# The decayed state of a chunked scan, made by VectorE in place of GpSimd

### What is the reference?

```
def step(h, ins):                 # h: batch, 48 heads, 128 states, 64 channels
    x_t, B_t, C_t, dt_t = ins
    dA = jnp.exp(A * dt_t)[..., None, None]
    h = dA * h + B_t[..., :, None] * x_t[..., None, :]
    y_t = jnp.einsum('bhnp,bhn->bhp', h, C_t) + D_param[None, :, None] * x_t
    return (h, y_t)
```

### What was edited?

`h_dec` is computed by VectorE, right behind `c_dec` and `h_next` in the slot before the one that uses it, in the same order of chunks. GpSimd's program loses the operation and its waits for the decay row, `h_next` and `c_dec`. The load of the next decay row waits on the same semaphore as before (`hdec_done`), which VectorE now counts up.

```
@@ VectorE
                         dve.tensor_tensor(h_next[:, :, :], h_dec[:, :, :],
                                           p_s[:, 0:GC].rearrange("p (h c) -> p h c", h=GH), ALU.add
                                           ).then_inc(h_done, 1)
+                if s >= -1 and exists(g, s + 1) and (s + 1) % CHUNKS < CHUNKS - 1:
+                    i_next, q_next = (s + 1) // CHUNKS, (s + 1) % CHUNKS
+                    if q_next == 0 and i_next % BATCH == 0:
+                        wait(dve, h_in, 1, g, i_next // BATCH + 1, 16)
+                    wait(dve, h_done, 12, g, state_count(i_next, q_next) - 1)
+                    dve.tensor_tensor(h_dec[:, :, :], (h_next if q_next else h_first)[:, :, :],
+                                      e_of(g, s + 1)[:, :, P - 1:P].to_broadcast([P, GH, HEAD]), ALU.mult
+                                      ).then_inc(hdec_done, 1)
@@ GpSimd
-                if s >= -1 and exists(g, s + 1):
-                    i, q = (s + 1) // CHUNKS, (s + 1) % CHUNKS
-                    at = slice(((s + 1) % SLOTS) * P, ((s + 1) % SLOTS + 1) * P)
-                    wait_e(pool, g, s + 1)
-                    if q < CHUNKS - 1:
-                        if q == 0:
-                            state = h_first
-                            if i % BATCH == 0:
-                                wait(pool, h_in, 1, g, i // BATCH + 1, 16)
-                        else:
-                            state = h_next
-                        wait(pool, h_done, 12, g, state_count(i, q) - 1)
-                        if q == 0:
-                            wait(pool, cdec_done, 16, g, s + 2)
-                        pool.tensor_tensor(h_dec[:, :, :], state[:, :, :],
-                                           e_of(g, s + 1)[:, :, P - 1:P].to_broadcast([P, GH, HEAD]), ALU.mult
-                                           ).then_inc(hdec_done, 1)
```

### What does the profiler show before the change?

One profiled execution on the slowest core, in us unless ns is written; L12 is line 12 of the kernel. 1 busy time (PEld: TensorE's weight loads), 2 busy tenths in 40 slices (PEclk: granted clock), 3 DMA queues, 4 the chain that ended last, 5 costly groups with the idle time before them and its releaser, 6 DMA issues. The chain is left out here.

```text
span 1580.7 us, 29601 instructions
## 1 busy us (share of the span) xinstructions
PE 1447.8 (92%) x8726; PEld 1050.5 (66%) x8726; DVE 1295.1 (82%) x2800; ACT 1184.2 (75%) x2904; POOL 582.4 (37%) x669
## 2 busy tenths in 40 slices
PE   6765799999999999999999999999999996598997
PEld 2553677777777777777777777777777774244443
DVE  7433698898988988888888889889889887798886
ACT  2444998788788788887887887877878874477886
POOL 6330223333333333333333333333333334784442
PEclk9986999999999999999999999999999997799999
DMA  4136653444343443444344344343443427100000
GB/s 140 40 91 232 206 170 118 122 120 128 112 136 118 125 121 125 120 122 129 110 131 120 126 126 113 126 123 118 124 125 117 128 88 267 76 15 21 20 20 34
DMA packets 101078, 181.92 MB, mean 115 GB/s; under 512 B 16080, under 2 KB 25296, under 8 KB 99216
## 3 DMA queue, kind: packets, MB, share of 16 engines
q1 hardware_dynamic: 99648, 175.94, 35.7%
q0 software_dynamic: 1280, 4.20, 0.9%
HBM read 164.50 MB, written 15.60 MB: 114 GB/s over the span
## 5 line engine op out<-in xcount | busy, mean ns | idle before, releaser
L870 PE MATMUL p_proj<-x_hi,wi_hi 128*128 128x512 f32 x768 | 237.8, 431 | 30.6 <-DVE conv L1244 17.2
L1015 ACT ACTIVATE m_t<-cum_row,cum_col 128x128 f32<-128x128 f32 x764 | 242.9, 391 | 15.4 <-DMA cum_row<-cum_scratch 8.4
L1335 POOL TENSOR_TENSOR g_lo<-gate,g_hi 128x256 fp32r<-128x256 f32 x192 | 146.7, 764 | 220.6 <-issue 126.4
L1240 DVE SCALAR_TENSOR_TENSOR conv<-p_proj,half,conv 128x511 f32<-128x511 f32 (+2 forms) x288 | 214.7, 746 | 6.8
L870 PE MATMUL p_proj<-x_lo,wi_hi 128*128 128x512 f32 x768 | 209.6, 395 | 0.0
L870 PE MATMUL p_proj<-x_hi,wi_lo 128*128 128x512 f32 x768 | 208.2, 393 | 0.0
L870 PEld LDWEIGHTS p_proj<-x_hi,wi_hi 128*128 128x128 f32 x768 | 138.5, 190 | 71.2 <-DVE conv L1244 24.0
L1351 POOL TENSOR_TENSOR h_dec<-h_next,e_row 128x256 f32<-128x256 f32 x95 | 84.1, 885 | 275.8 <-DVE h_next L1291 275.8
L1284 DVE TENSOR_TENSOR c_dec<-e_row,c_t 128x512 f32<-128x512 f32 x190 | 131.4, 692 | 63.4 <-DMA e_row<-ecum_scratch 62.8
L1330 POOL TENSOR_TENSOR y_acc<-y_acc,sq 128x256 f32<-128x256 f32 x178 | 131.7, 740 | 107.9 <-ACT sq L1040 101.0
L870 PEld LDWEIGHTS p_proj<-x_lo,wi_hi 128*128 128x128 f32 x768 | 145.3, 189 | 34.0
(11 more groups left out here) (212 smaller groups left out, 2950.8 us busy)
## 6 DMA issues: line engine op xcount, KB each, us to landing
cum_row<-cum_scratch SPq DMA_DIRECT2D x191, 256.0 KB, 3.2
e_row<-ecum_scratch SPq DMA_DIRECT2D x190, 256.0 KB, 3.5
stage<-in_w_in SPq DMA_DIRECT2D x48, 256.0 KB, 3.7
acc<-in_w_ffn SPq DMA_DIRECT2D x12, 1024.0 KB, 7.8
stage<-in_w_ffn SPq DMA_DIRECT2D x48, 256.0 KB, 4.3
stage<-in_w_out SPq DMA_DIRECT2D x24, 256.0 KB, 3.7
tern_scratch<-piece SPq DMA_DIRECT2D x46, 128.0 KB, 1.8
tern<-tern_scratch SPq DMA_DIRECT2D x11, 512.0 KB, 11.6
```

Of the source, the lines that this page charges most:

```text
L870: last = pe.matmul(out, w[c], x[c], start=(p == 0 and c == 0 and not begun), stop=(p == len(passes) - 1 and c == len(w) - 1 and not more))
L1015: ins = act.activation(m_t[:, (s + 1) % 2, h, :], cum_of(g, s + 1)[:, h, :], ACT.Relu, scale=-1.0, bias=cum_col[:, at, h:h + 1])
L1240: dve.scalar_tensor_tensor(out=cv[:, back:], in0=p_proj[j % 2][:, 0:SEQ - back], scalar=half[:, 6 * j + tap:6 * j + tap + 1], in1=cv[:, ba ...
L1335: pool.tensor_tensor(g_lo[:, (s - 1) % 2, :, :], gate[:, :, :], g_hi[:, (s - 1) % 2, :, :], ALU.subtract).then_inc(glo_done, 1)
```

### How fast was the old version?

| | before |
|---|---|
| median of 3 runs | 1585.08 us |
| profiled execution: time, span | 1582.46 us, 1580.7 us |
| mean granted TensorE clock (share of full) | 0.972 |
| busy: TensorE, VectorE, ScalarE, GpSimd | 1447.8, 1295.1, 1184.2, 582.4 us |
| busy in 600 to 800 us (mixer): TensorE, VectorE, ScalarE, GpSimd | 197.46, 172.66, 163.31, 69.52 us |
| VectorE in 300 to 1200 us, idle before `c_dec` until the decay row landed | 41.4 us in 43 waits |

### What happened to the run time?

Slower: a run takes 0.74% more time than it did.

| | before | after |
|---|---|---|
| median | 1585.78 us (4 runs, 1584.32 to 1586.83) | 1598.77 us (4 runs, 1596.27 to 1601.33) |
| ratio, 95% interval | | 1.0074, 1.0051 to 1.0096 |
| span of the profiled execution | 1580.7 us | 1594.7 us |
| mean granted TensorE clock | 0.972 | 0.972 |
| busy: TensorE, VectorE, ScalarE, GpSimd | 1447.8, 1295.1, 1184.2, 582.4 us | 1452.4, 1327.2, 1186.7, 468.9 us |

The kernel became 13.0 us slower. The loss lies in the mixer: its last `c_dec` begins at 1318.02 us before and at 1332.95 us after, and the clock is the same.

The account below looks back on a forecast made before the run. TensorE sets the mixer's pace but waits for VectorE's taps in two of four slots. 40 - 27 - 12 = +1 us, put at +3 us as not every shortened wait lies on TensorE's path: 1588 us, between 1572 and 1604 us.

Parts of the forecast that it names:

- Its reason for a cost: In the mixer, two of each three moved VectorE products stand right ahead of the taps; the third is absorbed in slack.
- strongest way to the other side: TensorE's own work hides most of the 96 added operations, earlier row and freed SBUF access kept: near 1573 us.
- The added work on the path: VectorE ahead of the taps, for which TensorE waits: 96 added operations of 0.417 us cost 40 us.
- What comes back from GpSimd: VectorE's silu product no longer runs together with GpSimd's h_dec: at most (802 - 680) x 96 = 12 us back.
- The earlier decay row: VectorE's waits before c_dec: h_dec ends earlier, so some 60 row waits each shorten by some 0.45 us: 27 us back.

### Why was the prediction right in direction and too small in size?

**The main cause.** The kernel is 13.0 us slower (1598.77 against 1585.78 us) because the decayed state of a sequence's second chunk, 0.42 us of VectorE, now stands between `h_next` and the first taps, in a stretch in which VectorE has no gap and at whose end TensorE starts the next projection. With this product alone moved, the kernel took 13.3 us more than before; with the first chunk's alone, no more than before; with the third chunk's alone, 4.1 us more.

A round below is one sequence of a group, four chunks; there are 48. An interval runs from the start of the `c_dec` of one chunk to that of the next. The gate (L1222) and the silu product (L1227) are VectorE products that stand just behind `h_next` and ahead of the taps; `g_lo` (L1335) is a subtraction of GpSimd.

**Slower rather than faster: it came so, but the prediction hardly chose.** It forecast 3 us more (1588 us), which is within 0.2%, and gave slower by over 0.2% a chance of 0.40 and faster 0.36. Its reason for a cost holds: the products ahead of the taps lie on the path, and the first chunk's is absorbed (moved alone it gave a ratio of 0.9997, 0.9983 to 1.0011). Where a product stands sets the cost, and not how much work it is: 131 spare products on VectorE, whose result nobody reads, at the places of the change and with GpSimd's `h_dec` kept, cost 51 us; 131 where VectorE waits for a row or for ScalarE anyway cost 2.5 us (part of the 51 us is the gate, which they pushed behind the start of GpSimd's product and which then took 0.84 instead of 0.42 us). Its strongest way to the other side, that TensorE's own work hides most of the added operations, did not come about: the interval with the first taps grew by 0.43 us for a product of 0.42 us. The 1573 us given for it also don't follow from its terms, which with all of the added work hidden give 1585 - 27 - 12 = 1546 us.

**The added work on the path: sized right.** The prediction put two products of a round on the path in full, 96 x 0.417 = 40 us, less 12 us that come back from GpSimd, so 28 us. The two intervals with taps grew by 0.43 and 0.02 us, 22 us in 48 rounds, with all that came back in them.

**What comes back from GpSimd: right for the silu product, one term short.** The prediction took at most 12 us for the silu product, slowed by GpSimd's `h_dec` (802 ns, 680 without). It fell to 682 ns; behind the third chunk's `c_dec` that is 0.91 to 0.68 us, 11 us in 48 rounds. So the third chunk's product costs 4.1 us and the second chunk's 13.3 us, though both take 425 ns: ahead of the first taps GpSimd's product had slowed nothing. What the prediction did not have is the 3-column add behind the second taps, which fell from 0.38 to 0.25 us, 6 us in 48 rounds; with these, 40 - 11 - 6 = 23 us, near the 22 us of the intervals. It is not `h_dec` that slows this add: in the kernel before it takes 0.16 us alone and 0.43 us in the mean when it begins during GpSimd's `g_lo`. It got shorter in each of the kernels with one product moved too (0.30 to 0.32 us), so it hangs on when the two meet.

**The earlier decay row: this step failed.** The prediction gave back 27 us: some 60 waits of VectorE for the row, of about 1 us each, each 0.45 us shorter, as the row's load is issued behind `h_dec` and this ends earlier on VectorE. It does end earlier, by 0.36 us in the median, counted from the start of `h_next` (0.87 against 1.23 us). But the waits were 62.8 us before (59 waits) and 64.5 us after (57).

- 25.0 us of them (24 waits) stand before the first chunk's `c_dec`. That row's load waits for the fourth chunk's `c_dec`, in both kernels, as no `h_dec` is made for that chunk. These waits grew to 31.9 us. They also grew with the third chunk's product alone moved (30.4 us), but hardly with the first's or second's (25.1 and 26.5 us). They grew as much (31.9 us) with spare products on VectorE and GpSimd's `h_dec` kept, where the silu product was no longer slowed either; why they grow is not shown.
- Before the third and fourth chunk's `c_dec` VectorE had waited 4.0 us in all, and waited 1.6 us after. The loads of these rows left 0.36 us earlier in the median, and the rows only lay ready longer.
- The other 33.9 us, before the second chunk's `c_dec`, fell to 31.0 us. This load left 0.53 us earlier in the median, 0.41 us in the mean, and took 4.10 us to land instead of 3.88 us.

Moreover, SyncE issues its loads in the order of its program, one behind the other. Its waits before, then after (total, times, longest):

```profile
SPq L750 <- ACT m_t L1015: 622.7, 190, 5.7
...
SPq L767 <- POOL h_dec L1351: 186.9, 124, 4.2
```

```profile
SPq L750 <- ACT m_t L1015: 698.3, 190, 5.8
...
SPq L767 <- DVE h_dec L1299: 121.7, 117, 3.2
```

L750 is the load of another row, `cum_row`, which waits for ScalarE; L767 is the decay row's. So the decay row's load itself waits 65 us less, and the load ahead of it 76 us more. Where the row's product ended early, the load went out only behind the other one: in the kernel after, `h_dec` of 704.06 us is done at 704.47, `cum_row`'s load goes out at 705.12 when ScalarE lets it, and the row's at 705.49.

What came of the earlier row is at most the 0.25 us by which the interval from the first to the second chunk's `c_dec` shrank, 12 us in 48 rounds. The other waits in it fell too (for ScalarE's exponentials from 22.9 to 13.6 us), and with the first chunk's product alone moved the load left 0.48 us earlier in the median, but the interval stayed as it was (5.97 against 5.95 us), with the product's own 0.42 us in it. How much of the 12 us is the earlier row stays open.

**The sum.** Per round, 0.43 + 0.02 us where the taps are, 0.12 us more before the first chunk's `c_dec`, and 0.25 us less before the second's: 0.32 us, 15 us in 48 rounds in the profiled executions (13.0 us by the medians). The prediction had 28 us of cost on the path where 22 us were measured, and took off 27 us for the row where at most 12 us came back and 6 us were lost elsewhere. So the row's term was off by some 21 us and the path's by 6 us the other way. The two partly cancelled, which is luck, and the range held the result, as it reached 16 us to either side; the forecast of +3 us fell short by 10 us through the row.

### What carries over to other kernels?

Before work is moved to an engine, look at which stretch of it ends a wait of the engine that sets the pace. The same 0.42 us, once per round, cost 13.3 us in one slot of four, and nothing measurable in another. A transfer gets earlier by an earlier producer only where that producer is what it waits for last, and helps only where somebody waits for it: sort the waits by slot, and read the issuing engine's own waits and the load ahead of it first. And where instructions of two engines slow each other, a small shift of one behind the start of the other can cost as much again as the shift.

### What did the runs show of the hardware?

The gate (two inputs in SBUF) took 0.42 us when it began ahead of GpSimd's product of the same shape, and 0.84 us when it began 0.24 us behind it; it then ended some 0.28 us behind GpSimd's product (726.59 + 0.80 = 727.39 against 726.83 + 0.84 = 727.67). In the kernel with spare products on VectorE 116 gates began 0.08 to 0.25 us behind the start of GpSimd's product; they took 0.78 to 0.85 us, and the end was 0.28 us behind that of GpSimd's product in the median, so the gate's end went by the other's end and not by its own start. With the spare product on GpSimd, 33 gates began within 0.03 us of it; there the gate took 0.42 us, and GpSimd's product 0.91 instead of 0.80 us. One thing doesn't fit: in the kernel before, 11 gates that began 0.43 us behind the start of a GpSimd product with a record of 1.94 us took 0.42 us all the same, and no run here says why. The taps, which read one input from PSUM, took 2.31 us for three, with or without GpSimd at work. I had not expected that a product which nobody waits for could cost the kernel 34 us, as the spare one on GpSimd beside the change did. The Trainium skill, page "SBUF — State Buffer", section "Who interferes with whom", has the rule that a VectorE instruction with two SBUF inputs contends with a GpSimd instruction that reads SBUF, while one with at most one SBUF input, outside certain modes of VectorE, does not, and that the order of issue decides which of the two is blocked. By that rule, the trace agrees but for those 11 gates: 0.84 us for the gate begun second against 0.42 us begun first, and 2.31 us in both cases for the taps.
